# Another order of the work in the loop of a decoder layer: x products in a row, transposes in a row, table work in later steps

## The edit

TensorE transposes two x tiles one step later, in the odd steps, behind the x product; the transpose of the skipped x leaves `scan` and follows those four. So an even step's x product is followed by the odd step's, apart from each fourth step, where the y transposes stand between. On VectorE `weigh` follows the silu instead of leading the step. The line parts leave the prologue for steps 3, 5 and 7, the group table goes from steps 1, 2, 4, 5 to 4, 6, 8, 12, the first unit of the down weights from step 7 to 15, and the stores and loads of the tables follow.

```diff
@@ -48,15 +48,15 @@
 NIB_RING = 3
 LOOP, DRAIN = 7, NF - 7
 SCALE_STEP, SCALED, UNPACK_STEP = TILES + 3, 10, 30
-LINE_STEP, HOT_STEP = 8, 20
+LINE_STEP, LINE_OUT, HOT_STEP = 8, 17, 20
 ZS_OF = ((0, 3), (3, 2), (5, 1))
 ZS_ROWS = GU_GROUPS * sum(n for _, n in ZS_OF)
 GU_LINES, DN_LINES = GU_GROUPS * 2 * FF // P, DN_GROUPS * HID // P
 LINES = GU_LINES + DN_LINES
 FEAT_STEP = 24
-LOOP_STEP = 7
-LEAD = 2
-GROUP_STEPS = (1, 2, 4, 5)
+LOOP_STEP = 15
+LEAD = 1
+GROUP_STEPS, SPLIT_STEPS = (4, 6, 8, 12), (3, 5, 7)
 GU_LOADS = 4
 PRE = ("late", "x_tok", "shift_gu", "shift_dn", "group_dn")
 LATE_LOADS = len(PRE)
@@ -505,18 +505,6 @@
             nc.vector.scalar_tensor_tensor(out=K["line"][:, 1, :], in0=K["line_nib"], scalar=1.0, in1=K["line"][:, 0, :],
                                            op0=ALU.add, op1=ALU.mult).then_inc(K["line_z"], 1)
 
-        def split_lines():
-
-            dve.wait_ge(K["line_z"], PACK + 1)
-            for part in range(3):
-                left = K["line"] if part == 0 else K["rest"]
-                if part > 0:
-                    dve.wait_ge(K["split"], 2 * part - 1)
-                    nc.vector.tensor_tensor(K["rest"], K["line"] if part == 1 else K["rest"], K["line_parts"][:, part - 1], ALU.subtract)\
-                        .then_inc(K["split"], 1)
-                    dve.wait_ge(K["split"], 2 * part)
-                nc.vector.tensor_copy(K["line_parts"][:, part], left).then_inc(K["split"], 1)
-
         def taps_main(n):
             dve.wait_ge(K["v0"], n + 1)
             for lag in range(1, TAPS):
@@ -611,8 +599,6 @@
                 nc.vector.tensor_tensor(knqn[:], K["kn_col"][:], K["qn_col"][:], ALU.mult).then_inc(S["knqn"], 1)
             if p == LINE_STEP:
                 expand_lines()
-            if p == LINE_STEP + 1:
-                split_lines()
             if on(p, KEY_LAG + 6, TAPPED) is not None:
                 taps_main(p - KEY_LAG - 6)
             if on(p, KEY_LAG + 6, KT) is not None:
@@ -814,7 +800,7 @@
 
                 if n == 0:
                     load_decays(1)
-                if n == W_RING:
+                if n == LINE_OUT:
                     sp.wait_ge(K["line_z"], PACK + 1)
                     sp.dma_start(dram["sz_rows"].rearrange("g h -> (g h)").rearrange("(p c) -> p c", c=P),
                                  line[GU_LINES:LINES, 1, :]).then_inc(T["st_z"], 16)
@@ -822,13 +808,13 @@
                     for part in range(3):
                         sp.dma_start(dram["sc_parts"][part].rearrange("s (p c) -> p s c", c=P), line_parts[:, part])\
                             .then_inc(T["st_parts"], 16)
-                if n == W_RING + 2:
+                if n == LINE_OUT + 3:
                     sp.wait_ge(T["st_parts"], 48)
                     for part in range(3):
                         sp.dma_start(K["tab_dn"][32 * part:32 * part + DN_GROUPS, :],
                                      dram["sc_parts"][part, 0, GU_LINES * P:].rearrange("(g h) -> g h", g=DN_GROUPS))\
                             .then_inc(T["ld_tab"], 16)
-                if n == 3 * W_RING:
+                if n == LINE_OUT + 5:
                     sp.wait_ge(T["clear"], 1)
                     for part in range(3):
                         sp.dma_start(table[32 * part:32 * part + GU_GROUPS, :],
@@ -890,19 +876,23 @@
                         ins = nc.tensor.transpose(bank_tr[:, o:o + P], xs[:, (2 * k + j) % XS_RING, toks], K["ident"][:])
                 ins.then_inc(S["tr"], 1)
 
+            def transpose_skip(k):
+
+                q, pair = k // 2, k % 2
+                pe.wait_ge(S["xd"], 2 * k + 2)
+                if pair == 0:
+                    reach(pe, S["yg"], q)
+                skipped = xd[:, 2 * k % XD_RING:2 * k % XD_RING + 2, :].rearrange("p j t -> p (j t)")
+                nc.tensor.matmul(bank_y[:, pair * P:pair * P + P], skipped, K["ident"][:], start=True, stop=False,
+                                 is_transpose=True, skip_group_check=True)
+
             def scan(k):
 
                 q, pair = k // 2, k % 2
                 pe.wait_ge(S["x_dt"], k + 1)
                 pe.wait_ge(S["score"], q + 1)
                 pe.wait_ge(S["far"], q + 1)
-                pe.wait_ge(S["xd"], 2 * k + 2)
-                if pair == 0:
-                    reach(pe, S["yg"], q)
                 rows = [slice(j * OWN, j * OWN + OWN) for j in range(2)]
-                skipped = xd[:, 2 * k % XD_RING:2 * k % XD_RING + 2, :].rearrange("p j t -> p (j t)")
-                nc.tensor.matmul(bank_y[:, pair * P:pair * P + P], skipped, K["ident"][:], start=True, stop=False,
-                                 is_transpose=True, skip_group_check=True)
                 for s, decayed in enumerate((score, far)):
                     for u in range(2):
                         o = pair * P + u * HEAD_DIM
@@ -973,8 +963,10 @@
             for p in range(STEPS):
                 if at(p, 0) is not None and p >= AHEAD:
                     project_x(p)
-                if at(p, 4, 2) is not None:
-                    transpose_x(at(p, 4, 2))
+                if at(p, 5, 2) is not None:
+                    transpose_x(at(p, 5, 2))
+                if at(p, 7, 2) is not None:
+                    transpose_skip(at(p, 7, 2))
                 if at(p, 12, QUAD) is not None:
                     transpose_y(at(p, 12, QUAD))
                 if at(p, 18, PER_GROUP) is not None:
@@ -1412,9 +1404,19 @@
                                                    in1=K["hot_dn"][:, part], op0=ALU.is_equal, op1=ALU.add)\
                         .then_inc(S["hot"], 1)
 
+            def split_lines(part):
+
+                left, parts = line if part == 0 else K["rest"], line_parts
+                if part == 0:
+                    dve.wait_ge(K["line_z"], PACK + 1)
+                else:
+                    dve.wait_ge(K["split"], 2 * part - 1)
+                    nc.vector.tensor_tensor(K["rest"], line if part == 1 else K["rest"], parts[:, part - 1], ALU.subtract)\
+                        .then_inc(K["split"], 1)
+                    dve.wait_ge(K["split"], 2 * part)
+                nc.vector.tensor_copy(parts[:, part], left).then_inc(K["split"], 1)
+
             for p in range(STEPS + 1):
-                if at(p, 5, 2) is not None:
-                    weigh(at(p, 5, 2))
                 if at(p, 13, QUAD) is not None:
                     weigh_channels(at(p, 13, QUAD))
                 if at(p, 19, PER_GROUP) is not None:
@@ -1425,6 +1427,8 @@
                     silu(p - 2)
                 if at(p, 1) is not None and p - 1 >= TAPPED:
                     tap(p - 1, 2)
+                if at(p, 5, 2) is not None:
+                    weigh(at(p, 5, 2))
                 if at(p, 10, QUAD) is not None:
                     gate_y(at(p, 10, QUAD))
                 if at(p, 1) is not None and p - 1 >= TAPPED:
@@ -1433,6 +1437,8 @@
                     gate_of(at(p, 2, QUAD))
                 if p < TILES and at(p, 22, PER_GROUP) is not None:
                     accumulate(at(p, 22, PER_GROUP))
+                if p in SPLIT_STEPS:
+                    split_lines(SPLIT_STEPS.index(p))
                 if p in GROUP_STEPS:
                     expand_groups(GROUP_STEPS.index(p))
                 if p > 0 and unit_of(p - 1) is not None:
```

## What the kernel has to compute

```python
proj = hidden_states @ in_proj_w.T
gate, xBC, dt = jnp.split(proj, [INTER, INTER + CONV_DIM], axis=-1)      # 8192 gate, 8192 x + B, C
conv = jax.lax.conv_general_dilated(xBC_t, conv_w, ..., feature_group_count=CONV_DIM)   # 4 taps
xBC = jax.nn.silu(conv + conv_b)
y = _ssd(x, Bm, Cm, D, dt, dt_bias)       # scores @ (x * dt) + x * D
yg = y * jax.nn.silu(gate)
out = (yg_g * rstd) @ out_proj_w.T
x = _layernorm(x + out)
# later: h = silu(x @ w_gu[:, :INTER]) * (x @ w_gu[:, INTER:]);  h @ w_d
# w = sc[g_idx] * (wq - zq[g_idx]), 4-bit wq and zq, one scale for each group
```

## The kernel as it stood

| | before |
|---|---|
| median of 3 runs | 317.79 us (317.09 to 319.61) |
| the profiled execution: its own time, its span | 316.16 us, 314.4 us |
| TensorE (PE) busy | 287.7 us, 92% |
| VectorE (DVE) busy | 250.9 us, 80% |
| ScalarE (ACT) busy | 207.3 us, 66% |
| GpSimd (POOL) busy | 147.5 us, 47% |
| PE, DVE busy in 160 to 180 us | 20.00, 17.99 of 20 us |
| moved by DMA | 71.25 MB, mean 227 GB/s |
| raw_w loads (512 KB), issue to landing | 11.2 us |

### Its profile

The page is one execution under the profiler, slowest core; times in us unless marked ns, Lnnn a source line. Parts: engine busy times, 40 slices in busy tenths (PEclk is TensorE's granted clock), DMA queues, the critical chain, the costliest instruction groups (busy, mean ns, idle before and its releaser), DMA issues. The chain is left out here.

```text
span 314.4 us, 7896 instructions; the slowest of 8 cores (310.6 to 314.4 us)
## 1 busy us (share of the span) xinstructions
PE 287.7 (92%) x2665; PEld 220.9 (70%) x2665; DVE 250.9 (80%) x599; ACT 207.3 (66%) x572; POOL 147.5 (47%) x128
## 2 busy tenths in 40 slices
PE   0889999879999988999999999999999989899991
PEld 0888668669888877788778887888788742454440
DVE  3288689999998966989889997898897879987713
ACT  4698545778898776698988978778879710130200
POOL 0353307187586473666847648648567410000000
PEclk9999999999999999999999999999999999999997
DMA  7999897986999999899999899999999800000000
GB/s 199 331 323 297 231 248 212 314 254 148 277 313 287 291 308 308 272 307 271 286 325 265 288 309 278 305 290 258 340 250 297 351 7 2 0 3 0 2 0 17
DMA packets 23551, 71.25 MB, mean 227 GB/s; under 512 B 4390, under 2 KB 4714, under 8 KB 23000
## 3 DMA queue, kind: packets, MB, share of 16 engines
q1 hardware_dynamic: 23512, 70.76, 75.1%
HBM read 70.37 MB, written 0.38 MB: 225 GB/s over the span
## 5 line engine op out<-in xcount | busy, mean ns | idle before, releaser
L1583 POOL TENSOR_TENSOR w_lo<-raw_w,w_hi 128x512 fp32r<-128x512 f32 x61 | 79.4, 1301 | 69.1 <-ACT w_hi L1153 69.1
L141 DVE SCALAR_TENSOR_TENSOR v<-bank,first,v 128x256 f32<-128x256 f32 x192 | 91.8, 478 | 12.5 <-ACT v L1172 9.3
L134 PE MATMUL bank<-x_hi,w_hi 128*128 128x256 f32 (+1 forms) x256 | 77.8, 304 | 2.3 <-issue 1.5
L136 PE MATMUL bank<-x_hi,w_lo 128*128 128x256 f32 (+1 forms) x256 | 72.2, 282 | 0.0
L135 PE MATMUL bank<-x_lo,w_hi 128*128 128x256 f32 (+1 forms) x256 | 72.0, 281 | 0.0
L134 PEld LDWEIGHTS bank<-x_hi,w_hi 128*128 128x128 f32 x256 | 48.4, 189 | 24.2 <-issue 20.5
L135 PEld LDWEIGHTS bank<-x_lo,w_hi 128*128 128x128 f32 x256 | 48.5, 189 | 0.0
L136 PEld LDWEIGHTS bank<-x_hi,w_lo 128*128 128x128 f32 x256 | 48.4, 189 | 0.0
L1172 ACT ACTIVATE v<-bank,first 128x256 f32<-128x256 f32 x62 | 34.6, 558 | 13.0 <-PE bank L136 13.0
L1192 ACT ACTIVATE m_e<-csb,k_tok 128x64 f32<-128x64 f32 x128 | 36.9, 338 | 3.8 <-DMA csb<-cs_rows 3.8
L1153 ACT ACTIVATE w_hi<-raw_w 128x512 fp32r<-128x512 f32 x61 | 37.9, 621 | 1.3 <-DMA raw_w<-in_w_main 1.3
(11 more groups left out here) (224 smaller groups left out, 533.0 us busy)
## 6 DMA issues: line engine op xcount, KB each, us to landing
raw_w<-in_w_main SPq DMA_DIRECT2D x64, 512.0 KB, 11.2
m_raw_o<-in_w_out SPq DMA_DIRECT2D x25, 512.0 KB, 10.1
raw_w<-in_w_pair SPq DMA_DIRECT2D x8, 512.0 KB, 10.8
csb<-cs_rows SPq DMA_DIRECT2D x16, 256.0 KB, 9.8
raw_w<-in_w_out SPq DMA_DIRECT2D x7, 512.0 KB, 9.4
m_w_dn<-in_q_dn SPq DMA_DIRECT2D x10, 256.0 KB, 10.1
q_gu<-in_q_gu SPq DMA_DIRECT2D x4, 344.0 KB, 16.8
p_wk<-in_wk_t SPq DMA_DIRECT2D x1, 1024.0 KB, 15.0
```

What stands on the lines that cost most here:

```text
L134: nc.tensor.matmul(out, w_hi, x_hi, start=first, stop=False)
L136: return nc.tensor.matmul(out, w_lo, x_hi, start=False, stop=last)
L141: return nc.vector.scalar_tensor_tensor(out=v[:, 0:n], in0=pre[:, PAD - lag:PAD - lag + n], scalar=conv_w[:, col, TAPS - 1 - lag:TAPS - la ...
L1583: nc.gpsimd.tensor_tensor(w_lo[:, n % HALVES, :], raw_w[:, slot(n), HID:], w_hi[:, n % HALVES, :].bitcast(F32), ALU.subtract).then_inc(S[" ...
```

## On the chip

The edit cost 3.8% of the run time.

The changed kernel takes 330.19 us (median of 4 runs, 328.54 to 331.17), the one before 318.7 us in the same call. The ratio is 1.0378, with a 95% interval of 1.0329 to 1.0428: 3.8% slower. The profiled execution took 329.78 us, its slowest core has a span of 328.0 us, against 316.16 and 314.4 us before.

The account below looks back on a forecast made before the run. TensorE was taken to bound the middle of the loop, VectorE to be tighter at its start. Gains of 1.3 + 3.8 + 1.0 + 2.0 = 8.1 us gave 309.7 us; with 1.3 us given back, 311.0 us, range 306.0 to 317.0.

Parts of the forecast that it names:

- The table as an unlikely way: Strongest counter-case: table loads land late, TensorE stands once for several us, VectorE becomes the bound; about 322 us; slower 0.08.
- The other half of that way: In each pair VectorE, stalled on the transposes, becomes the bound at 0.2 us a pair; part of the 322 us case.
- VectorE's share at the start of the loop (2 us): Loop start: VectorE tighter at 18.69 of 20 us, TensorE idle 2.9 us; moving table work away gains 2 us of those.
- Two x products in a row (1.3 us): Mid-loop TensorE: adjacent x products in about 16 of 32 pairs save 0.08 us each, 1.3 us.
- The fifth transpose (3.8 us): Mid-loop TensorE: skip transpose as fifth of the row saves 0.12 us of its 0.21, times 32, 3.8 us.
- The weighted y (1 us): Gate products wait 0.8 us for the weighted y; weigh_channels now runs ahead of weigh, which gains 1 us.
- TensorE as the sole bound: Mid-loop, 160 to 180 us: TensorE busy 20.00 of 20 us, VectorE 17.99, so TensorE issue time saved counts in full.
- the order's own risks: 1.3 us given back: weigh waits on TensorE mid tap chain on an engine 90% busy, and loads must come faster.

## Afterwards

### Why the prediction was wrong

**The main cause.** The prediction named 311.0 us, 306 to 317; measured were 330.19 us, 3.8% more than before. The largest part of that is a wait on TensorE for tab_dn, the scale table of the down weights, when the first unit (the matmul that expands those scales) comes in step 15: 0.8 to 6.5 us by core, 3.4 us in the mean, and on the core with 6.5 us another 2.2 us, since TensorE then ran on at half the clock. With the stores and loads of that table, and those of the gate and up tables behind them, two turns of SyncE's load loop (two load steps) earlier and nothing else changed the ratio fell from 1.0378 to 1.0152. The second part is a wait on ScalarE in step 4 for the second block of csb, the running sums from which it works out the decays, 4.4 us in the mean; with that load issued earlier alone the ratio was 1.0236, with both 1.0106. The sum of the prediction held neither wait. The kernel before with the new order alone took 1.0028 (0.9992 to 1.0065).

**The table as an unlikely way.** The prediction gave the late table as the strongest way to the other side, about 322 us, and put 8% on slower. The wait was foreseen; the size of the lead was wrong, and with it the chance. It took load step 20 to be four loop steps or 12 us ahead of the unit, and landings of 10 to 11 us. The landing was about right (7.7 to 11.8 us by core), but the loads went out only 5.3 to 6.9 us ahead of TensorE's question. SyncE works its list in order, and the list puts the ring's own 512 KB loads ahead of the table. And the table travels twice: it is stored, and only when that has landed is it loaded; on core 0 the two ways took 21.8 us, though the load's issue stood only 0.7 us for the store there and not at all on the other cores. A number that stands in the profile, 10 to 11 us to landing, set against a lead that was only counted, deserved more than 8%. The other half of that way, VectorE stalled on the transposes and so the bound, did not come: its wait for them, 7.5 us in the kernel before, was 3.7 us in the changed one, each on its slowest core.

**VectorE's share at the start of the loop (2 us).** The step was that work taken from VectorE's prologue and first nine steps comes back as time. It holds for the prologue: the loop started 1.7 us earlier in the mean, 57.9 to 56.2 us. But steps 6 to 14, which got line parts and group work, took 24.1 instead of 22.8 us. The trace of core 0 shows a way for it, which no run tested: VectorE's part of the group table takes 1.55 us, ScalarE then waits 1.46 us for VectorE's taps, its weight copy and GpSimd's low half stand behind that wait, and TensorE stands idle for 1.09 us before its next x product:

```profile
80.96 1.55 DVE L1403 SCALAR_TENSOR_TENSOR hot_dn<-w_whole,group_dn,hot_dn 96x688 bf16<-96x688 bf16 x1
...
84.65 0.39 ACT L1177 ACTIVATE bank<-v 128x256 f32<-128x256 f32 x1 [1.46 <-DVE v L141]
...
87.04 0.36 PE L134 MATMUL bank<-x_hi,w_hi 128*128 128x256 f32 x1 [1.09 <-issue]
```

And ScalarE reached step 4 before its csb had landed, 4.4 us of waiting in the mean against 1.0. What was won was at once lost to the transfer that was next in line. The csb load is 256 KB and took 22.1 us to land on core 0, issued behind wq (1 MB), two x tiles' weights and the q_gu loads; issued ahead of them it took 13.3 us. This wait the prediction put at nothing. Part of this wait is not due to the change: with the old tables and the new order on another chip it was 2.8 us.

**Two x products in a row (1.3 us).** Missed. The step was that an x product right behind another saves 0.08 us of a slow first matmul. It counted 16 such pairs, but the sum of squares stands between two products as well, in one pair of four, which leaves 8. And in these the pair of steps takes 6.15 us, as before the change (6.17): the joint saves the first product's slow start, and the transposes, which had 0.36 us ahead of a product, take 0.43 us ahead of other work.

**The fifth transpose (3.8 us).** Missed. The step was that the transpose of the skipped x, moved behind four others, costs 0.09 instead of 0.21 us. 0.35 us for four was read as 0.09 us for each, and the single one's 0.21 us as dear. But the surplus belongs to the joint with the other kind of work behind it, not to being alone: in the row the four take 0.44 us and the fifth 0.21 us, or 0.11 us where the unit follows, which then takes 0.31 instead of 0.23 us. Nothing is saved.

**The weighted y (1 us), and TensorE as the sole bound.** The wait of the gate products for the weighted y, 0.7 to 0.8 us on each core before, is no longer named in the changed kernel from 80 to 240 us; this step held, but the loop is 1.9 us slower from step 16 to 60. TensorE busy 20.00 of 20 us was taken as no wait at all. Matmul records overlap (0.28 us long, 0.12 us apart), so a gap of 0.2 us does not show in the busy time. The odd x product stood close behind GpSimd's low half of its weights already, and the four x transposes ahead of it covered that; moved behind it, TensorE asks earlier and waits. GpSimd's half in turn waits for ScalarE's weight copy, and ScalarE, which the prediction left out, was busy 18.87 of 20 us from 160 to 180 us in the kernel before. The prediction gave back 1.3 us for the order's own risks; its order brought nothing and cost 1.7 to 2.6 us in steps 16 to 60. That the order costs this is shown by both pairs of kernels that differ in it alone: 139.9 against 138.2 us with the new tables, 140.0 against 138.2 us with both waits nearly removed. That GpSimd's half is what it waits for is read from the times in the trace and was not tested by an experiment of its own.

**What stays open.** With both waits nearly removed and the old order the ratio is still 1.0040 (1.0009 to 1.0072). Left are waits for tab_dn of 0.3 to 2.6 us on six cores, one for csb of 2.2 us, 1.6 us in steps 6 to 14 and 1.2 us behind step 60; how much each of them costs, and how much is the chip (the spans of the kernel before were some 2.5 us longer in the mean on the chips of these runs than in its profile), was not separated. That the bytes ahead in the queue made the table late is argued from the traces; the run with the earlier table shows that the lead was too short, and there the landing of the cores that waited was no shorter (10.6 to 11.3 us).

### What to carry to other kernels

The lead of a small transfer is the time from its issue to its first use, read against what is queued ahead of it, not a count of steps: a table that was in time at 4.1 us lead with 0.5 MB issued in the 5.5 us ahead of it was 6.5 us late at 5.3 us lead with 2.6 MB ahead, and a table that is stored and loaded again goes through the queue twice. Before work is taken off the front of a pipeline, look for the transfer that would be asked for next. And where records overlap, a busy engine can still wait: compare the start of its work with the end of each input, before its order is credited with gains.

### What the runs showed of the hardware that was not expected

- What a transpose of 128x128 costs hangs on what follows it: 0.20 to 0.21 us for one ahead of the scan and 0.11 us for the same one ahead of the unit, 0.43 to 0.44 us for four ahead of another transpose, 0.36 us for four ahead of an x product. A price per transpose can't be read from one neighbourhood.
- The order of waits matters to their size: removing the wait for csb alone (4.4 to 0.1 us in the mean) made the later one for tab_dn larger, 3.4 to 5.8 us.
- One wait of 6.5 us took the granted clock of TensorE to 0.50, and the work behind it ran 4.87 us instead of 2.66 us.
- Three loads of 10 KB landed 10.6 to 11.3 us after their issue with 1.3 to 1.8 MB issued in the 5.5 us ahead of them, and 7.7 to 11.8 us with 2.6 to 2.8 MB: the bytes ahead alone do not tell the landing.
